# Three partial tables in place of four, loads in chunk order, and a reordered phase between two graph layers

**Profiler page.** The page is one execution under the profiler, slowest core; times in us unless marked ns, Lnnn a source line. Parts: engine busy times, 40 slices in busy tenths (PEclk is TensorE's granted clock), DMA queues, the critical chain, the costliest instruction groups (busy, mean ns, idle before and its releaser), DMA issues.

```text
span 2803.6 us, 80907 instructions
## 1 busy us (share of the span) xinstructions
PE 2633.2 (94%) x24252; PEld 2239.3 (80%) x24252; DVE 1615.1 (58%) x4287; ACT 896.0 (32%) x2011; POOL 2060.6 (74%) x1831
## 2 busy tenths in 40 slices
PE   4799999999999998979999999999999999999994
PEld 2577777777777777869999999999999999999971
DVE  5465555555555555326666666666666666666653
ACT  1111111111111112124444444444444444444432
POOL 3577777777777774336888888888888888888882
PEclk9999888998988987559999999999999999999997
DMA  4443433433433432247888888888888888888865
GB/s 130 115 110 106 102 103 104 107 107 100 110 100 103 108 102 67 116 156 132 142 143 144 142 144 141 144 142 144 144 141 145 143 143 143 143 144 142 143 104 174
DMA packets 388993, 355.58 MB, mean 127 GB/s; under 512 B 60992, under 2 KB 340928, under 8 KB 388416
## 3 DMA queue, kind: packets, MB, share of 16 engines
q0 software_dynamic: 150528, 141.40, 34.5%
q1 hardware_dynamic: 228256, 204.77, 26.0%
q10 hardware_dynamic: 10176, 9.03, 1.1%
HBM read 244.75 MB, written 135.90 MB: 136 GB/s over the span
## 4 chain that ended last, share of the span: by engine, by line
PE 57%; POOL 20%; issue 14%; DMA 3%; DVE 2%; ACT 1%; SPq 0%; DVEq 0%; POOLq 0%; ACTq 0%
POOL gat L670 20%; PE ps_o L1008 13%; PE ps_w L998 12%; PE ps_d L1017 9%; PE ps_o L1006 9%; PE ps_x L1030 6%; PE ps_x L983 3%; DMA gat<-f,gidx 2%; PE ps_r L942 1%; PE ps_y L959 1%; PE ps_y L957 1%; DMA tab<-summed,sidx 1%; PE ps_y L958 0%; PE ps_y L960 0%; DVE tc L1104 0%
## 5 line engine op out<-in xcount | busy, mean ns | idle before, releaser
L717 POOL DMA_INDIRECT tab<-summed,sidx x784 | 1217.5, 1553 | 276.5 <-issue 215.0
L670 POOL DMA_INDIRECT gat<-f,gidx x784 | 751.6, 959 | 243.1 <-issue 232.5
L1231 DVE TENSOR_TENSOR prod<-ps_w,xg 128x768 f32<-128x768 f32 x392 | 375.5, 958 | 283.4 <-PE ps_w L998 179.6
L1008 PE MATMUL ps_o<-ro_v,prod 128*128 128x96 f32 x3136 | 479.6, 276 | 0.0
L1008 PEld LDWEIGHTS ps_o<-ro_v,prod 128*128 128x128 f32 x3136 | 414.1, 192 | 0.0
L998 PE MATMUL ps_w<-hid,wf 64*128 64x128 f32 x4704 | 369.6, 290 | 1.1 <-DVE prod L1231 1.1
L826 ACT ACTIVATE xg<-ps_x 128x768 f32<-128x768 f32 x392 | 296.3, 808 | 201.1 <-PE ps_x L1030 194.5
L998 PEld LDWEIGHTS ps_w<-hid,wf 64*128 64x128 f32 x4704 | 294.4, 188 | 69.3 <-issue 44.6
L1017 PE MATMUL ps_d<-msg,same 128*128 128x193 f32 x1568 | 332.6, 334 | 1.3 <-ACT summed L845 1.3
L1006 PE MATMUL ps_o<-ro_s,prod 96*128 96x96 f32 x1568 | 330.8, 293 | 0.6 <-DVE msg L1242 0.6
L1100 DVE TENSOR_TENSOR ta<-ps_w,gat 128x512 f32<-128x512 f32 x196 | 135.5, 692 | 279.6 <-DMA gat<-f,gidx 222.4
(11 more groups left out here) (193 smaller groups left out, 3393.6 us busy)
## 6 DMA issues: line engine op xcount, KB each, us to landing
src_bc<-in_src_rows SPq DMA_DIRECT2D x196, 256.0 KB
tabw<-feat SPq DMA_DIRECT2D x784, 36.0 KB
ea<-in_ea SPq DMA_DIRECT2D x196, 128.0 KB
feat<-fst SPq DMA_DIRECT2D x25, 576.0 KB, 2.8
gat<-f,gidx POOLq DMA_INDIRECT x784
hot_dst<-in_dst_rows SPq DMA_DIRECT2D x98, 128.0 KB
hot_dir<-sh_rows SPq DMA_DIRECT2D x98, 128.0 KB
dst_bc<-hot_dst SPq DMA_DIRECT2D x196, 64.0 KB
```

Source lines behind the costliest of these rows:

```text
L670: pool.indirect_dma_start(out=gat[:, r % 4, k, :], out_offset=None, in_=t["f0"], in_offset=bass.IndirectOffsetOnAxis(ap=gidx[:, r // 4, at ...
L717: pool.indirect_dma_start(out=t["tabs"][into[k]], out_offset=bass.IndirectOffsetOnAxis(ap=sidx[:, r, k:k + 1], axis=0), in_=summed[:, r, k ...
L1008: last = pe.matmul(ps_o[:, k, 96 + 64 * c:192 + 64 * c], prod[:, ur % 2, k, 1 + c, :], ro_v[:, c, :], start=True, stop=True)
L1231: dve.tensor_tensor(prod[:, r % 2, :, :, :].rearrange("p k c e -> p k (c e)"), ps_w4[:, :, 0:3 * P], xg[:, r // 2, r % 2 * 2:r % 2 * 2 + 2 ...
```

**Timings so far.**

- measured time, median of 3: 2812.96 us
- profiled execution: 2806.21 us, span 2803.6 us
- TensorE busy: 2633.2 us (94%)
- GpSimd busy: 2060.6 us (74%)
- VectorE, ScalarE busy: 1615.1 us, 896.0 us
- scatters, GpSimd: 784 of 1553 ns
- gathers, GpSimd: 784 of 959 ns

**Computes.**

```python
# layer 1: gathers node rows at src, segment sum at dst
h = gelu(gelu(edge_attr_8 @ Wfc1 / 8**.5) @ Wfc2 / 8.0);  w = h @ Wfc3 / 8.0
mid = products(w, f[src], edge_attr_4)
agg = segment_sum(mid, dst) / 32**.5
x = layernorm(x + sc + alpha * (agg @ Wl2))
# layer 2: gathers node rows at dst, segment sum at src
sh1 = 3**.5 * edge_attr_3 / norm(edge_attr_3)          # the directions
w = relu(edge_attr_64 @ W_fc1) @ W_fc2
tp = products(w, node[dst], sh1)
agg = segment_sum(tp, src) / 32
out_s = agg_s @ W_out_s + skip_s;  out_v = agg_v @ W_out_v + skip_v
x = layernorm(x + concat(silu(out_s[:, :64]), sigmoid(out_s[:, 64:96]) * out_v))
```

**Change tried.** It uses three tables for the second layer's sums, and TensorE adds all three; GpSimd's addition of two of them is gone. The loop of scatters is unrolled by 12 pairs. At the end SyncE issues all loads, chunk by chunk, the table of the last scatter last; ScalarE's loads are gone, and the scale of the last layer norm moves from VectorE to GpSimd. Between the layers ScalarE takes the three squares of the directions, the rest of that work on VectorE is spread over the chunks, matmuls with results that nobody reads stand at the joins and among the first ten updates, and the first loads and the first hidden matmuls of the second layer stand ahead of the join.

```diff
-NTAB = 4
+NTAB = 3
+AHEAD = 3 * FT + 1
+TURN = 12
+PER = 2 * TURN // NTAB
...
 # GpSimd, second layer
                 def scatter(u, j, r):
                     into = [(r * 2 + k) % NTAB for k in range(2)]
                     for k in range(2):
-                        since(pool, tab_in[into[k]], 16 * (j * 2 + r // 2))
+                        since(pool, tab_in[into[k]], 16 * (j * PER + (r * 2 + k) // NTAB))
                     settled(pool, sidx_done, u + 1, passed)
                     for k in range(2):
                         pool.indirect_dma_start(
                             out=t["tabs"][into[k]],
...
-                steps(pool, NPAIR, scatter, 4, 4)
-                def pair(m):
-                    pool.wait_ge(tin_a[m], 32)
-                    pool.tensor_tensor(tsum[...], tabs[..., 0, ...], tabs[..., 1, ...], ALU.add)
+                steps(pool, NPAIR, scatter, TURN, TURN)
...
 # SyncE, the end
+                late = (TILES - 1) % NTAB
+                early = [(late + 1) % NTAB, (late + 2) % NTAB]
+                for k in early:
+                    sp.wait_ge(tab_in[k], 16 * len(range(k, TILES, NTAB)))
+                    for m in range(2):
+                        load_table(k, m, tin_a)
+                sp.wait_ge(tab_in[late], 16 * len(range(late, TILES, NTAB)))
+                for m in range(2):
+                    load_table(late, m, tin_b)
+                for m in range(2, NC):
+                    for k in early:
+                        load_table(k, m, tin_a)
+                    load_table(late, m, tin_b)
...
 # SyncE, between the layers
+                    if u == AHEAD:
+                        sp.wait_ge(r_ready, NT)
+                        sp.wait_ge(diag_done, 2 * NC)
+                        load_hot(0, 0)
+                        load_hot(1, 1)
+                        load_edges(0, 0)
+                        load_src(0, 0)
...
 # ScalarE, between the layers
+                for c, square in enumerate((nrm[:, 0, :], nrm[:, 1, :], rel_f[:, :])):
+                    act.activation(square, sh[:, :, c], ACT.Square).then_inc(square_done, 1)
...
 # TensorE
                             for u in range(m * FT, (m + 1) * FT):
                                 update(u)
+                                if m < 2:
+                                    idle_matmuls(pe, ps_idle[:, 0:256], ident[:, :], 1, 2)
...
-                def join(k):
+                def join(k, bank, count):
                     pe.drain().then_inc(joined, 1)
+                    idle_matmuls(pe, bank[:, :], ident[:, :], count)
                     pe.wait_ge(joined, 5 * k)
...
+                    join(1, ps_h1w, 3)
                     nodes()
-                    join(2)
+                    pe.wait_ge(w_in4, 16 * (8 + 2 * len(WF2_PARTS)))
+                    hidden(0, 0, 0)
+                    join(2, ps_idle, 6)
...
 # VectorE, between the layers
-                        layer_norm_scale(dve, link, mv, ntmp, rstd, ln_var, ln_root, slice(m * FT, (m + 1) * FT), m + 1)
+                        dve.tensor_scalar(ntmp[:, 1, tiles], mv[:, tiles, 1], EPS, None, ALU.add).then_inc(ln_var, 1)
+                        if 0 < m < NC - 1:
+                            parts[m - 1]()
+                        layer_norm_scale(dve, link, ntmp, rstd, ln_root, tiles, m + 1)
```

More of the change, by code:

```diff
@@ L63 @@
 NPAIR = TILES // 2
-RING5 = 4
+AHEAD = 3 * FT + 1
+TURN = 12
+assert (2 * TURN) % NTAB == 0 and TURN % 4 == 0
+PER = 2 * TURN // NTAB
 EPS = 1e-5
@@ L422, in gnn_kernel @@
             dcur = sb(c2, "dcur", [P, G])
-            ps_h1, ps_h2 = (pb(c2, n, [P, 512])[:, 0:256] for n in ("ps_h1", "ps_h2"))
+            ps_h1w, ps_h2w = (pb(c2, n, [P, 512]) for n in ("ps_h1", "ps_h2"))
+            ps_h1, ps_h2 = ps_h1w[:, 0:256], ps_h2w[:, 0:256]
             ps_w = [pb(c2, f"ps_w{i}", [P, G, 256]) for i in range(2)]
@@ L444, in gnn_kernel @@
             attr_in, sq_done, root_done = sem(cs, "attr_in"), sem(cs, "sq_done"), sem(cs, "root_done")
+            square_done = sem(cs, "square_done")
             wnz, wn_in2 = sem(cs, "wnz"), sem(cs, "wn_in2")
@@ L454, in gnn_kernel @@
             ps_y = [pb(c3, f"ps_y{i}", [P, 512]) for i in range(2)]
+            ps_idle = pb(c3, "ps_idle", [P, 512])
             r_ready, al_done, xp_done, bs_done, mv_done = (sem(cs, n) for n in ("r_ready", "al_done", "xp_done", "bs_done", "mv_done"))
@@ L504, in gnn_kernel @@
             goht_done, gx_ready, gstep, gfeat_done = (sem(cs, n) for n in ("goht_done", "gx_ready", "gstep", "gfeat_done"))
-            tabs = sb(c4, "tabs", [P, RING5, NTAB, FT, OW])
-            tsum = sb(c4, "tsum", [P, 2, FT, OW])
+            tabs = sb(c4, "tabs", [P, NC, NTAB, FT, OW])
             sg = sb(c4, "sg", [P, 2, FT, 96])
@@ L513, in gnn_kernel, with load_hot, load_edges, load_src @@
             tin_a, tin_b = ([sem(cs, f"tin_{n}{i}") for i in range(NC)] for n in "ab")
[L514 to L518, removed]
+            so_ready, sg_done, upd_done, res_done, bs5, mv5 = (
+                sem(cs, n) for n in ("so_ready", "sg_done", "upd_done", "res_done", "bs5", "mv5"))
+            lv5, shift_done, on_done, o_out = (
+                sem(cs, n) for n in ("lv5", "shift_done", "on_done", "o_out"))
+            half_set, ch6 = sem(cs, "half_set"), sem(cs, "ch6")
             joined = sem(cs, "joined")
             block = cs.enter_context(nc.Block())
[L522 to L529, removed]
             @block.sync
             def _(sp):
+                def load_hot(g, r):
+                    since(sp, hot4_done, g - 1)
+                    sp.dma_start(dst_bc[:, r, :], t["hot_dst"][bass.ds(g, 1), :, :].squeeze(0)).then_inc(hot_in[r], 16)
+                    sp.dma_start(dir_bc[:, r, :], t["hot_dir"][bass.ds(g, 1), :, :].squeeze(0)).then_inc(hot_in[r], 16)
+                def load_edges(g, r):
+                    sp.dma_start(ea64[:, r, :], t["ea64"][bass.ds(g, 1), :, :].squeeze(0)).then_inc(ea_in[r], 16)
+                def load_src(g, r):
+                    since(sp, same_done, g - 1)
+                    sp.dma_start(src_bc[:, r, :, :].rearrange("p k e -> p (k e)"),
+                                 t["src_rows"][bass.ds(g, 1), :].to_broadcast([P, GE])).then_inc(sb_in[r], 16)
                 sp.wait_ge(w_zero, 2)
@@ L578, in _ @@
                 sp.wait_ge(joined, 5 * 1)
+                sp.dma_start(sh[:, :, :], t["ea3"]).then_inc(attr_in, 16)
                 sp.wait_ge(wnz, 1)
@@ L585, in _ @@
                     sp.dma_start(wn_v[q, 1, V * c:V * c + V], t["L1_gnn_W_skip1"]).then_inc(wn_in2, 16)
-                sp.dma_start(sh[:, :, :], t["ea3"]).then_inc(attr_in, 16)
                 sp.wait_ge(wz, 3)
@@ L614, in _ @@
                 sp.wait_ge(joined, 5 * 2)
[L616 to L619, removed]
                 def load_window(g, r):
-                    settled(sp, x_ready, g - 1, passed)
-                    sp.dma_start(ea64[:, r, :], t["ea64"][bass.ds(g, 1), :, :].squeeze(0)).then_inc(ea_in[r], 16)
+                    if not isinstance(g, int) or g > 0:
+                        settled(sp, x_ready, g - 1, passed)
+                        load_edges(g, r)
                     _, first = nc.values_load_multi_w_load_instructions(
@@ L628, in load_window @@
                                      .rearrange("n (c f) -> (n c) f", c=4)).then_inc(tabw_in[r], 16)
[L630 to L633, removed]
                 def load4(g, j, r):
@@ L639, in load4, with load_table @@
                         load_window(g + 1, 1 - r)
-                    load_src(g, r)
-                load_hot(0, 0)
-                load_hot(1, 1)
+                    if not isinstance(g, int) or g > 0:
+                        load_src(g, r)
                 load_window(0, 0)
                 split_steps(sp, NGRP, 0, load4, 2, short=2)
-                load_tables(sp, (0, 1), tin_a)
+                def load_table(k, m, landed):
+                    sp.dma_start(tabs[:, m, k, :, :], tile_rows(t["tabs"][k], m)).then_inc(landed[m], 16)
+                late = (TILES - 1) % NTAB
[11 more added lines that the diff above has]
+                    load_table(late, m, tin_b)
                 for m in range(NC):
@@ L718, in scatter @@
                             out=t["tabs"][into[k]],
-                            out_offset=bass.IndirectOffsetOnAxis(ap=sidx[:, r, k:k + 1], axis=0),
-                            in_=summed[:, r, k, 0:OW], in_offset=None, compute_op=ALU.add,
+                            out_offset=bass.IndirectOffsetOnAxis(ap=sidx[:, r % 4, k:k + 1], axis=0),
+                            in_=summed[:, r % 4, k, 0:OW], in_offset=None, compute_op=ALU.add,
                         ).then_inc(tab_in[into[k]], 16)
-                steps(pool, NPAIR, scatter, 4, 4)
@@ L724, in pair, with link6 @@
-                def pair(m):
-                    pool.wait_ge(tin_a[m], 32)
-                    since(pool, so_ready, m - 1)
```

(120 more changed lines are left out.)

**Outcome.** The edit cost 10.0% of the run time.

The changed kernel took 3098.36 us (median of ten runs, 3066.04 to 3109.18), the kernel before 2808.68 us in the same comparison (2803.74 to 2813.33): a ratio of 1.1004, 95% interval 1.096 to 1.1047. The profiled execution took 3086.57 us, with a span of 3084.7 us.

A forecast was written before the change was run, and what follows sets the result against it. The prediction took TensorE and GpSimd, neck and neck in the second layer, as the bound, with landing plus hand-over limiting the pair period. 2813 + 155 - 65 gave about 2900 us, range 2735 to 3040.

The forecast's parts named there:

- the direction and the mechanism: Second layer: TensorE and GpSimd run neck and neck, delays reach the end, pair period at least landing plus hand-over; slower 0.63.
- the size of the loss: Second layer: 392 pairs times 0.4 us, some 155 us lost.
- I estimate 3.8 to 4.2 us, so a period of about 4.1 us: Second layer: a scatter lands in 3.8 to 4.2 us, so the pair period is about 4.1 us in place of 3.73.
- The hand-over: Second layer: added to landing time in the lower bound on the pair period; given no size of its own.
- The landing: Second layer: time until a scatter has landed, estimated at 3.8 to 4.2 us with DMA engines 82% busy.
- The forecast's source at the end of the layer: Last vector sum waits for a scatter issued at 2720.05 and starts at 2723.72: landing about 3.6 us.
- the gains: Between the layers, at the end and from loads ahead of the second layer: together some 65 us won.
- 45 us between the layers: Between the layers: unread matmuls raise part to full clock and VectorE's direction work leaves the chain, winning 45 us.
- 5 us for early loads: Ahead of the second layer: its loads give 5 us.
- 15 us at the end: At the end: early tables load first and a quarter less is read, winning about 15 us.
- 23 us from the last scatter to the first gate: End of the kernel before: first gate starts at 2758.76, 23 us after the last scatter was issued.
- The other side: Second layer: landing stays at 3.5 us, period holds at 3.73 us, gains stand alone, about 2745 us; faster 0.33.

**Why the prediction was right and wrong.**

**The main cause.** The change made GpSimd's scatters the limit of the second layer, through the number of tables and the place of a wait together. With three tables the second scatter of a pair goes to the table that the first scatter of the pair just before used, and both waits stand ahead of the pair's first issue; so each pair starts only when a scatter issued one pair ago has landed. That stretched the pair period (from one pair's first scatter to the next one's) from 3.73 to 4.58 us, 332 us in all. Moving the second wait behind the first issue, with three tables kept, brought the kernel from 3098 to 2773 us; four tables in the changed kernel gave 2756 us; and the old kernel, with four tables and that one wait added, went from 2810 to 3135 us, in a single run.

**Right: the direction and the mechanism.** The prediction said that TensorE and GpSimd run neck and neck in the second layer, that any delay there reaches the end, and that the pair period can't be less than a scatter's landing time (from its start until its last write is confirmed) plus the hand-over (from there to the start of the next scatter). All of it is in the traces: TensorE, busy for 1456.52 of 1458 us in the layer before, is busy for 1497.83 of 1758 us after; landing is the largest item of the chain; and over 370 pairs of the layer a mean landing of 3.64 us and a mean hand-over of 0.94 us add up to the period of 4.58 us.

**Wrong: the size of the loss.** The step that failed is "I estimate 3.8 to 4.2 us, so a period of about 4.1 us". It names a sum of two terms and then prices one, the landing. The hand-over was left at next to nothing, and it is 0.94 us. The landing was put somewhat too long: the scatters that the pairs wait for land after 3.64 us on average, hardly longer than at the end, where six of seven took 3.48 to 3.60 us. So the mean period lies 0.85 us over the old one, where 0.4 us was forecast: 332 us lost and not 155. The measured 3098 us lies above the range.

For the kernel before, a landing of 3.8 to 4.2 us was near the truth: its scatters in the layer landed after 4.2 us on average. In the changed kernel the two scatters of a pair differ. The first comes after an idle stretch of about 1.1 us and lands after 3.64 us, the second comes 0.30 us behind the first and lands after 4.12 us. The forecast's source at the end of the layer was sound, though the row is a copy by ScalarE and not, as the prediction has it, a vector sum: it gave 3.6 us.

The row that came nearest to a price for the hand-over was the gap of 0.30 us ahead of each scatter in the kernel before. It is what remains when the waits are already satisfied. When the queue really stands in a wait, 0.8 to 1.0 us pass from the landing to the next scatter's start, in 352 of the 370 pairs. That the work behind the wait is otherwise done while the previous scatter's 1.55 us run is the likely reason; it was only argued.

The Trainium skill's page "Perfetto Trace Analysis", section "DMA Instruction — SWDGE (GPSIMD)", says that the profiled end of such an instruction is the end of descriptor generation, not of the transfer. This case agrees: the row of a scatter is 1.55 us long and its landing comes 3.43 us or more after its start. The Trainium skill's page "DMA: Bandwidth & Descriptors", section "Anatomy of one DMA — SWDGE (gpsimd) path", gives about 2.0 us of fixed cost for one DMA, setup and completion together, mostly the receipt of the last write. Here that fits only what follows the scatter's row: the landing comes 2.1 us behind the row's end on average for the first scatter of a pair and 2.5 us for the second. Counted from the scatter's start the measured 3.64 and 4.12 us are well above the page's figure.

**Nearly right in sum: the gains.** The prediction took 45 us between the layers, 5 us for early loads and 15 us at the end, 65 in all. The profiled execution shows 29.6 us up to the first scatter, where 50 was forecast, and 20.9 us at the end, 51 in all. So the sum is nearer than its parts, of which one gave some 20 us less than forecast and one 6 us more. The changed kernel with four tables won 54 us against the kernel before. At the end the prediction counted 23 us from the last scatter to the first gate in the kernel before; its row was ScalarE's table load, 23.9 us after, and the gate itself came 25.2 us after. Between the layers the matmuls that nobody reads went with a higher clock for only part of the way: granted 1.00 from 1087 to 1110 us (0.54 before), 0.73 to 1165 us (0.50 before), and 0.55 to 1238 us (0.50 before). A value between 0.50 and 1.00 is a stretch spent partly at 1.2 and partly at 2.4 GHz. How much of the missing 20 us the clock accounts for was not measured by a run of its own; VectorE's and ScalarE's parts of the change were not tried alone either.

**The other side, that landing at 3.5 us leaves the period at 3.73 us,** had the landing nearly right and fell with the hand-over.

**What to carry to other kernels.**

When buffers in a ring are reduced, count the distance in issues from each wait to the issue it waits for, and note where the wait stands: a wait pulled ahead of a pair shortens the distance by one slot, and here that cost 325 us with three tables. A gap seen where nothing waits is no price for a wait that really stalls. Add the landing time, counted from the issue's start, and the hand-over, and compare the sum with the slots between the two issues: here 4.58 us against two slots of 1.86 us, which are too short, or three, which make 5.6 us. Three tables were enough once each scatter waited for its own.

**What was not expected of the hardware.**

- A stalled GpSimd queue needs 0.7 to 1.0 us from a scatter's landing to the next scatter's start (0.93 us on average with four tables and one wait more, 0.94 us with three); where nothing stalls, 0.30 us lie between two scatters.
- Landing is not one number: 3.48 to 3.60 us for six of the seven scatters that the last pairs wait for, 3.64 us on average for the first scatter of a pair in the changed kernel's layer, 4.12 us for the second, and up to 5.4 us for single ones, with the DMA engines 68% busy over the layer. Whether the load, or how closely a scatter follows the one before it, makes the difference was not tried.
- The granted clock between the layers differs between executions with the same code in that stretch: from 1110 to 1165 us it was 0.73 in the changed kernel, 0.66 in the one with four tables and 1.00 in the one with a wait per scatter, whose first scatter started 12 to 20 us earlier than theirs. That is one execution of each. Executions of the changed kernel alone differ too: their mean granted clock went from 0.937 to 0.957, and the two at 0.957 were the shortest, 3066 and 3068 us, where the longest took 3109 us at 0.941. So the three values say nothing about the three kernels, and what decides them was not tried.
- With a wait per scatter the period is 3.80 us and not 3.75 as with four tables, 19 us over the layer. Scatters of 1571 ns against 1558 make 10 us of it, and idle time of GpSimd ahead of them (287.1 against 279.2 us) most of the rest. In 61 of the 71 gaps over 0.35 us, the scatter began 0.8 to 1.0 us after the landing of the one three before it: three slots cover most landings, but not the longest.
